# Stacked attention inputs: store shape, place of the first stack loads, and the engine that writes the rows of ones

## The edit

The stores of L3 are made in three for each 128 rows, one for each part, instead of one. The first loads of stacks for batches 1 and 2 move from the start of `attention_core` into `attention_inputs`, ahead of the stores of block 7, in both attentions. The ones of the k stacks are written by VectorE at the start of `attention_core`, with a semaphore for TensorE's pass 2, and no more by GpSimd in `attention_inputs`; GpSimd's fill of `v_sb` moves ahead of its first norm.

```diff
-        stores = 96 if rope else 32
...
-                    rows = scratch[j, :, :, n * TB:(n + 1) * TB]
-                    if rope:
-                        for part in range(3):
-                            for c in range(KC):
-                                to = rows[part].rearrange("(h c e) t -> c h e t", c=KC, e=HD // KC)[c]
-                                sp.dma_start(to, parts[j][:, part, c * TB:(c + 1) * TB]).then_inc(stored[j], 16)
-                    else:
+                    for part in range(3):
+                        rows = scratch[j, part, :, n * TB:(n + 1) * TB]
                         for c in range(KC):
-                            sp.dma_start(rows[:, c * P:(c + 1) * P, :].rearrange("a p t -> p a t"),
-                                         parts[j][:, :, c * TB:(c + 1) * TB]).then_inc(stored[j], 16)
+
+                            to = rows.rearrange("(h c e) t -> c h e t", c=KC, e=HD // KC)[c] if rope else \
+                                rows[c * P:(c + 1) * P, :]
+                            sp.dma_start(to, parts[j][:, part, c * TB:(c + 1) * TB]).then_inc(stored[j], 16)
                 if n == NB - 2:
...
-                    stacks.load(sp, 0, 0)
+                    for b in range(BATCH - 1):
+                        stacks.load(sp, 0, b)
             for j in range(2):
-                sp.wait_ge(stored[j], stores * NB)
+                sp.wait_ge(stored[j], 96 * NB)
...
         @block.gpsimd
         def _(g):
+            nc.gpsimd.memset(v_sb[:, :, :, HD:HD + 1], 1.0)
             pre.gpsimd(g, 0)
             pre.gpsimd(g, 1)
-            nc.gpsimd.memset(v_sb[:, :, :, HD:HD + 1], 1.0)
-            g.drain()
-            for stack in stacks.k:
-                nc.gpsimd.memset(stack[STACK:STACK + 2, :], 1.0)
-                g.drain()
...
-            for b in range(1, BATCH - 1):
-                stacks.load(sp, 0, b)
...
                 if slot == 0:
                     wait(pe, row_ready, 64 * (item + 1))
+                    wait(pe, ones_ready, 1)
...
         @block.vector
         def _(v):
+            for i in range(SLOTS):
+                last = nc.vector.memset(k_st[i][STACK:STACK + 2, :], 1.0)
+            last.then_inc(ones_ready, 1)
             nc.vector.memset(nm[:], 0.0)
```

More of the change, by code:

```diff
@@ L560, in high @@
             def high(n, j):
-                wait(act, stored[j], n * stores)
+                wait(act, stored[j], n * 96)
                 if rope:
@@ L700, in attention_core @@
         nm_rows = [s.sb(f"nm_rows{i}", [P, BLOCK], BF16) for i in range(2)]
+        ones_ready = s.sem("ones_ready")
         s1_ready, s1_used = s.sem("s1_ready"), s.sem("s1_used")
```

## What the kernel has to compute

```python
# L0: with rotary embedding
q = (x @ w_q.T).reshape(b, s, H, HD); k = ...; v = ...
q = _apply_rope(q, cos, sin); k = _apply_rope(k, cos, sin)
att = jnp.einsum('bqhd,bkhd->bhqk', q, k) / jnp.sqrt(HD)
att = jax.nn.softmax(att, axis=-1)
y = jnp.einsum('bhqk,bkhd->bqhd', att, v).reshape(b, s, H * HD)
return y @ w_o.T
# L3: no rotation, and a relative position bias
scores = jnp.einsum('bhqd,bhkd->bhqk', q, k) * SCALING + position_bias
attn = jax.nn.softmax(scores, axis=-1)
ctx = jnp.einsum('bhqk,bhkd->bhqd', attn, v)
return ctx.transpose(0, 2, 1, 3).reshape(b, s, D_MODEL) @ Wo.T
```

## Baseline

| what | value |
|---|---|
| time, median of 3 | 5112.21 us (5089.33 to 5544.83) |
| time of the profiled execution | 5112.21 us |
| its span | 5110.4 us |
| busy PE / DVE / ACT / POOL | 86% / 70% / 56% / 45% |
| `attention_inputs` L0, about 25 to 157 us: DMA share, rate | 0.40, 113 GB/s |
| `attention_inputs` L3, about 3664 to 3777 us: DMA share, rate | 0.43, 143 GB/s |
| `attention_core` L0, 180 to 944 us: PE, DVE busy | 733.31 us, 609.63 us |

### Profiler output for the unedited kernel

How to read it: one execution, slowest core, us unless ns; L and a number is a source line. 1 busy time by engine, 2 the same in 40 slices (tenths; PEclk the granted TensorE clock), 3 DMA queues, 4 the chain that set the end, 5 groups by cost and what they waited for, 6 DMA issues and landing times. The chain is left out here.

```text
span 5110.4 us, 77237 instructions
## 1 busy us (share of the span) xinstructions
PE 4404.2 (86%) x23924; PEld 2228.3 (44%) x23924; DVE 3601.9 (70%) x5793; ACT 2884.8 (56%) x5178; POOL 2288.8 (45%) x2127
## 2 busy tenths in 40 slices
PE   8899999787895953299999999999889999999777
PEld 4233333454453831144444444445444444444444
DVE  7788888556754447988888888881267666667575
ACT  3566666300323315487787787772147677677353
POOL 4122222331652567888888888781112222222312
PEclk9899999978996976599999999999989999999989
DMA  4211111003312533355455454552131111111001
GB/s 123 61 33 33 33 32 34 10 16 83 67 25 90 155 99 98 89 151 146 133 155 150 139 157 139 149 162 74 64 111 45 45 46 45 45 44 45 22 1 34
DMA packets 260897, 406.66 MB, mean 80 GB/s; under 512 B 52133, under 2 KB 139713, under 8 KB 260289
## 3 DMA queue, kind: packets, MB, share of 16 engines
q1 hardware_dynamic: 253669, 383.80, 26.3%
q0 software_dynamic: 6912, 18.88, 1.4%
HBM read 349.26 MB, written 52.54 MB: 79 GB/s over the span
## 5 line engine op out<-in xcount | busy, mean ns | idle before, releaser
L904 DVE CUSTOM_DVE_ANT_0 banks<-banks,l3s_table 128x1024 f32<-128x1024 f32 x512 | 628.5, 1229 | 308.4 <-PE banks L830 302.1
L1010 ACT ACTIVATE l3s_probs<-banks,l3s_far_now 128x512 f32<-128x512 f32 (+4 forms) x1280 | 600.3, 514 | 293.2 <-PE banks L845 150.8
L899 DVE TENSOR_REDUCE l0s_peak<-banks 128x1 f32<-128x1024 f32 x512 | 609.2, 1212 | 141.9 <-PE banks L830 141.7
L1010 ACT ACTIVATE l0s_probs<-banks 128x512 f32<-128x512 f32 x1024 | 535.3, 600 | 262.6 <-PE banks L845 262.4
L2517 POOL TENSOR_TENSOR l_dbx<-l_u,l_bc 128x1024 f32<-128x1024 f32 x256 | 614.7, 2401 | 142.9 <-DVE banks L2903 103.0
L2527 POOL TENSOR_TENSOR l_ys<-l_ys,l_hc 128x1024 f32<-128x1024 f32 x240 | 579.6, 2415 | 110.5 <-DVE l_hc L2914 106.5
L2731 ACT ACTIVATE banks<-l_dt,l_decay 128x512 f32<-128x512 f32 x512 | 346.3, 688 | 241.7 <-DVE banks L2903 237.5
L2645 PE MATMUL banks<-l_hb,l_ring 128*128 128x512 f32 x1024 | 444.7, 595 | 4.2 <-DMA l_ring<-in_l2f_stream 2.3
L2645 PE MATMUL banks<-l_ha,l_ring 128*128 128x512 f32 x1024 | 446.1, 592 | 0.0
L845 PE MATMUL banks<-l3s_q_st,l3s_k_st 98*128 98x512 bf16 x1024 | 363.0, 386 | 26.7 <-issue 16.5
L2903 DVE TENSOR_TENSOR_SCAN banks<-banks,l_carry,l_dbx 128x512 f32<-128x512 f32 x256 | 329.3, 1288 | 72.7 <-ACT banks L2731 45.4
(11 more groups left out here) (454 smaller groups left out, 7958.3 us busy)
## 6 DMA issues: line engine op xcount, KB each, us to landing
l_bc<-l_bc_rows SPq DMA_DIRECT2D x256, 512.0 KB, 5.3
l_ring<-in_l2f_stream SPq DMA_DIRECT2D x176, 512.0 KB, 6.4
l3s_table<-bias_tables SPq DMA_DIRECT2D x16, 960.0 KB, 4.5
y_rows<-l1f_out_b SPq DMA_DIRECT2D x80, 128.0 KB, 1.7
qk_parts<-l0q_q_parts SPq DMA_DIRECT2D x48, 128.0 KB, 2.4
qk_parts<-l0q_k_parts SPq DMA_DIRECT2D x48, 128.0 KB, 2.4
l0s_q_st<-qk_parts SPq DMA_DIRECT2D x64, 96.0 KB
l0s_k_st<-qk_parts SPq DMA_DIRECT2D x64, 96.0 KB
```

What stands on the lines that cost most here:

```text
L899: nc.vector.tensor_reduce(out=peak[:, b % 2, t:t + 1], in_=s1[t % 2], axis=AX, op=ALU.max, negate=True).then_inc(s1_used, 1)
L904: nc.vector.tensor_tensor_reduce(out=s1[t % 2], in0=s1[t % 2], in1=rows, scale=1.0, scalar=LOW, op0=ALU.add, op1=ALU.max, accum_out=peak[: ...
L1010: last = nc.scalar.activation(columns(probs[b % 2][:, t, :], c0, c1), scores[:, c0 - half * 512:c1 - half * 512], ACT.Exp, scale=scale, **add)
```

## Expected

The prediction took both input stages to be bound by their ends, where SyncE's issues come last, and L3's steady blocks by TensorE. It summed 7 + 7 + 3 + 3 = +20 us, placed slightly under at 5130 us, within 5098 to 5165.

## On the chip

The edit cost 0.84% of the run time.

The changed kernel takes 5144.84 us (median of 6, 5123.87 to 5162.67) against 5111.27 us for the kernel before (median of 6). The ratio is 1.0084, 95% interval 1.0056 to 1.0110: slower by about 0.8%, within 2%. The two medians lie 33.6 us apart, but the one of the kernel before still counts two disturbed runs of 5544.83 and 5759.89 us that are not in the ratio, and the ratio stands for about 43 us (29 to 56). Timed a second time on another occasion the changed kernel took 5145.27 us against 5103.80, ratio 1.0072 (1.0050 to 1.0094), which stands for about 37 us (26 to 48).

The account below looks back on a forecast made before the run.

Parts of the forecast that it names:

- The L0 exit: End of the L0 inputs: twelve loads ahead of block 7's stores take about 8 us, 1.2 us spare, so about +7 us.
- The L3 exit: End of the L3 inputs: 8 us of loads plus twelve stores at 7.7 instead of 5.2 us, part hidden, +7 us.
- The steady blocks of L3: L3 inputs before the last block: paced by TensorE, the later store leaves ScalarE enough room; no cost counted.
- The fills of ones: Start of each core: four VectorE fills of 1024 elements take about 4 us and delay the maxima, +3 us per core.
- GpSimd's fills were off the path: Input stages: the fills taken from GpSimd were claimed to be off the path; no gain counted.
- The way to the other side: Input exits and first items: earlier loads cost nothing, first items lose their waits; with the scatter about 5100 us; no chance given.
- The reduction of the sum: Whole kernel: nearby runs of before differ by as much as +20 us, so the likeliest case was set slightly under it, 5130 us.

## Looking back

### Why the prediction was right in direction and range, and where its sum was off

**What was forecast.** 5130 us, within 5098 to 5165, slower by 20 us before a small reduction, with a chance of 0.94 for within 2%. Measured: 5144.84 us. The loss is about 43 us by the ratio of 1.0084, about 37 us by that of the second timing, and 35.0 us by the four touched stages of the profiles. The range held it and the direction was right; the size was not.

**Main cause.** SyncE issues twelve more stack loads (batches 1 and 2) before the stores of the last block of tokens, and the stage cannot close until those stores have landed. In the kernel before, the same loads were issued while the core already computed. With this part undone alone, the L0 inputs fell from 143.1 to 132.8 us and the L3 inputs from 130.0 to 118.9; with this part alone added to the kernel before, they rose from 132.1 to 141.8 and from 113.7 to 124.5, and the program took 1.0037 of the time. That is 20.5 us of the 35.0 in the four stages.

**The L0 exit: +7 forecast, 9.7 with the loads moved alone.** The step was right in its mechanism: the stores started 6.6 us after their data. The term was mis-sized because it stopped at the issue. The stores also landed later: SyncE's wait for the last of them rose from 1.7 us to 3.6, and to 4.3 with the loads moved alone. The wait rows of SyncE, of the kernel before and then of the changed one (engine and line, what was waited for, us in total, times, longest):

```profile
SPq L531 <- DMA qk_parts<-l0q_k_parts: 1.7, 1, 1.7
```

```profile
SPq L528 <- DMA qk_parts<-l0q_k_parts: 3.6, 1, 3.6
```

**The L3 exit: +7 forecast, 16.3 measured over the whole stage, 12.5 of them at its end.** This is the step that failed. It priced the loads at L0's 8 us. In L3 they follow the bias tables in the same queue (two loads of 960 KB and two of 156 KB), and the same twelve issues took 11.1 us, one row of three 3.46 us instead of 1.9. Issued behind the last stores instead, they took 7.9 us in L3 too, so the price hangs on what stands ahead in the queue. SyncE also came to them 0.9 us late, and the last stores started 12.1 us after their data.

The step then let 3.5 us of the loads and of the split stores together hide in the 7.5 us between the end of the last issue and the next stage. For the split that was right: from the start of the last stores to the opening it took 12.7 us before and 13.1 after, since the narrower stores took 1.6 us more to issue and 1.1 less after that. For the loads it was wrong. That time is no slack but, for the most part, the landing of the last stores, which comes after the issue whenever it is, and nothing of the 12.1 us hid in it.

**The steady blocks of L3: no cost forecast, 2.0 us measured.** TensorE does pace them, with no idle time over six blocks in either kernel (windows of 67.2 and 68.5 us). But the step held that the later stores leave ScalarE enough room, and for the last block they did not: ScalarE waited 4.0 us for the stores of the block before instead of 2.7 and began the last block 12.5 us after that one instead of 11.2. From the first high part of q to the last it took 81.6 us instead of 79.6, and 79.7 with the wide stores put back. With 1.2 us at the end of the stage the split is worth about 3.0 us.

**The start of the L3 inputs: nothing forecast, 2.0 us measured.** The high part of q of the first block comes 16.6 us after the opening instead of 14.6. GpSimd's fill of `v_sb`, put ahead of the first norm, was not free here: GpSimd reached the first `rstd` 4.0 us after the opening instead of 3.2, and TensorE its first work 6.9 us instead of 6.1, in every kernel that has this fill ahead. No run put that fill back alone, so its share is argued from the order of the rows. Over the rest TensorE was at a lower granted clock: from 12 to 15 us after the opening 0.50 instead of 0.90, and it was busy for all 3 us in either kernel.

**The fills of ones.** +3 us in each core was forecast from 485 ns for 512 elements. Four of 912 ns moved the first maximum of L0 from 1.1 us after the opening to 4.6, and with them back on GpSimd the cores were 3.6 and 4.9 us shorter; over all profiles the gap is about 3.6 to 3.9 us. The mechanism was right and the term a little small. The Trainium skill's page "VectorE: DVE Perf Modes", section "Zero memsets can be issued as uint32 (trn2)", says that a memset takes one cycle per element whatever its type, and that a memset of zeros of 1 or 2 bytes can be issued at four bytes per element. The trace agrees: 512 float32 elements take 485 ns and 1024 bf16 ones, the same number of bytes, 912 ns, and the zeros of `nm` stand as 16 uint32 elements. That GpSimd's fills were off the path held for the ones.

**The way to the other side** was that the earlier loads cost nothing at the exit and save the first items a wait. The first items had nothing to gain: with the loads moved alone the first exponential comes 17.5 us after the opening of the L0 core and with the loads where they were 17.4, and the L0 core takes 787.8 and 787.3 us. The exit had to be paid in full.

**The reduction of the sum.** 20 us were lowered to 18 for the spread of the runs. Spread is a reason for a wider range, not for a lower centre, and the terms that were off were all too small.

### What to carry to other kernels

A transfer's place before a barrier is priced by two things: the issue time on the queue's engine up to the last store, and the landing of that store. An apparently idle end of a stage is only slack if it would not move along with the issue. Count the issues ahead of the last store that the barrier waits for, and put loads that the next stage needs late behind the barrier, where the engine that issues them has nothing else to do.

Price an issue from the stage in which it will stand: the same twelve loads took 7.7 us in one, and 11.1 us in the other, where large loads stood just ahead of them. And a fill moved "off" a helper engine onto the one that paces the next stage is paid in full if it stands at that stage's opening.

### What the runs showed of the hardware that had not been expected

**The stack loads leave the DMA engines mostly idle.** Windows of the changed kernel over the twelve loads (L0), and over the twelve stores that follow (the last columns are clock, DMA share and GB/s):

```profile
148.70:156.40 7.70, 0.00 (x0) 0.00 (x0) 2.36 (x3) 1.04 (x1) 0.00 (x0) 0.50 0.25 81
156.50:164.10 7.60, 0.00 (x0) 0.00 (x0) 0.00 (x0) 0.00 (x0) 0.00 (x0) 0.50 0.68 206
```

The loads run at 81 GB/s and a share of 0.25, the stores at 206 GB/s and 0.68. The Trainium skill's page "DMA: Bandwidth & Descriptors", section "Why a DMA increments its semaphore by 16 and not by 1", says that a transfer is spread over the largest number of engines up to 16 that divides the slowest dimension of both sides (one of size 1 is passed over), the lowest-numbered ones first. These loads read [3 or 2 or 1] x 16 rows into 48, 32 or 16 partitions, which by that rule gives 3, 2 and 16 engines. The low share fits it, but a share averaged over all 16 engines can't show it. A backlog on those few would also explain why the stores behind it land 1.9 us later and why the issue slowed to 3.46 us behind the bias tables; no view here separates the engines, so both the spread and that link are argued, not shown.

**Unchanged code varied by up to 21 us from profile to profile through TensorE's clock.** The first feed-forward projection, 248 matmuls, took 77.6 us in the kernel before, 84.3 in the changed one and 63.7 with the ones put back:

```profile
1026.70:1104.30 77.60, 77.59 (x248) 46.89 (x248) 46.69 (x168) 7.08 (x7) 32.25 (x35) 0.75 0.00 0
```

```profile
1041.70:1126.00 84.30, 84.30 (x248) 50.42 (x248) 46.66 (x168) 7.08 (x7) 32.31 (x35) 0.69 0.00 0
```

```profile
1036.80:1100.50 63.70, 63.70 (x248) 39.42 (x248) 46.71 (x168) 7.08 (x7) 32.23 (x35) 0.93 0.00 0
```

The engine is busy throughout; the granted clock is 0.75, 0.69 and 0.93 of 2.4 GHz, so what differs is how long it stayed at the 1.2 GHz level at which it entered (0.50 in the stretch just ahead). It stayed there for long although the work was unbroken: in the changed kernel, from 1051 to 1091 us, TensorE was busy for all 40 us and the granted clock was 0.50, and it rose only in the 10 us after that (0.81, then 1.00). Why it rose earlier in one than in another was not looked into. It is why the stages were compared and not the spans.
